# Linear attention in 64x64 matmuls: the second chunk's two heads change halves in the output bank

### Which function is being tuned?

```python
def step(h, inp):                       # per sequence and head; h is 64x64
    q_t, k_t, v_t, a_t = inp            # a = sigmoid(x @ Wg)
    h = a_t[..., None] * h + k_t[..., None] * v_t[..., None, :]
    y_t = jnp.einsum('bhd,bhde->bhe', q_t, h)
    return (h, y_t)
...
y = _layernorm(y, gamma, beta)          # over all 1024 channels
return jnp.einsum('btd,ed->bte', y, Wo)
...
x = x + 0.5 * ffn(_layernorm(x), ...)   # r * (relu(k)**2 @ Wv)
x = x + attn(_layernorm(x), ...)
x = x + 0.5 * ffn(_layernorm(x), ...)
```

### What was edited?

In the output bank of the second chunk (c = 1) the two heads change places: head 0 is written to partitions 64 to 127 and head 1 to partitions 0 to 63. So `from_state` uses the quadrants (0, 0), (64, 64), (0, 64), (64, 0) in turn, where it used (0, 0), (64, 64), (0, 0), (64, 64). `intra` uses (0, 0), (0, 64), (64, 64), (64, 0), where it used (0, 0), (0, 64), (64, 0), (64, 64). ScalarE's square stays one instruction over both chunks, as its sums run over all partitions. Its copy to SBUF becomes three: the first chunk's 128 partitions x 256, and for the second chunk two of 64 partitions x 256 that put each head back to its own partitions.

```diff
+            def y_half(c, hh):
+
+                return hh if c == 0 else 1 - hh
+
...
             def intra(N):
...
-                            i = mm(PY[c][64 * hh:64 * hh + 64, 64 * b:64 * b + 64],
+                            y0 = 64 * y_half(c, hh)
+                            i = mm(PY[c][y0:y0 + 64, 64 * b:64 * b + 64],
                                    V[64 * c:64 * c + 64, v0:v0 + 64], st[N % 2][64 * c:64 * c + 64, s0:s0 + 64],
-                                   start=(b == 0), stop=False, tile_position=(64 * c, 64 * hh))
+                                   start=(b == 0), stop=False, tile_position=(64 * c, y0))
...
             def from_state(N):
...
-                            i = mm(PY[c][r, 64 * b:64 * b + 64], hp[N % 4][r, s0:s0 + 64], q[N % 4][r, t0:t0 + 64],
-                                   start=False, stop=(b == 3), tile_position=(64 * hh, 64 * hh))
+                            y0 = 64 * y_half(c, hh)
+                            i = mm(PY[c][y0:y0 + 64, 64 * b:64 * b + 64], hp[N % 4][r, s0:s0 + 64],
+                                   q[N % 4][r, t0:t0 + 64], start=False, stop=(b == 3),
+                                   tile_position=(64 * hh, y0))
...
             def y_evac(N):
...
-                e.copy(bct(yraw[a % 2][:, tile(j)]), y).then_inc(a_y, 1)
+                out = bct(yraw[a % 2][:, tile(j)])
+                e.copy(out[:, :, 0], y[:, :, 0])
+                for h in range(2):
+                    i = e.copy(out[64 * h:64 * h + 64, :, 1], y[64 - 64 * h:128 - 64 * h, :, 1])
+                i.then_inc(a_y, 1)
```

### What does the profiler show before the change?

One profiled execution on the slowest core, in us unless ns is written; L12 is line 12 of the kernel. 1 busy time (PEld: TensorE's weight loads), 2 busy tenths in 40 slices (PEclk: granted clock), 3 DMA queues, 4 the chain that ended last, 5 costly groups with the idle time before them and its releaser, 6 DMA issues.

```text
span 2632.0 us, 57559 instructions; the slowest of 8 cores (2626.2 to 2632.0 us)
## 1 busy us (share of the span) xinstructions
PE 2564.4 (97%) x19492; PEld 1206.7 (46%) x19750; DVE 2118.4 (80%) x3524; ACT 1266.6 (48%) x2384; POOL 218.1 (8%) x365
## 2 busy tenths in 40 slices
PE   6999999999999999999999999999999999999999
PEld 2444444444444444444444444444444444444444
DVE  5888888888778788788778887878877888888885
ACT  4444444444455555555555555555543444444441
POOL 1000000000001111111111111111110000000000
PEclk9999999999999999999999999999999999999999
DMA  9756897675433333334334433333473545444442
GB/s 161 157 131 157 188 199 144 156 152 141 128 68 76 78 76 87 89 86 92 75 78 78 90 84 91 87 73 77 92 218 117 146 107 144 119 122 145 99 142 97
DMA packets 218478, 305.77 MB, mean 116 GB/s; under 512 B 77904, under 2 KB 127056, under 8 KB 217168
## 3 DMA queue, kind: packets, MB, share of 16 engines
q0 software_dynamic: 79632, 134.26, 26.1%
q1 hardware_dynamic: 138560, 167.81, 22.8%
HBM read 243.32 MB, written 109.05 MB: 134 GB/s over the span
## 4 chain that ended last, share of the span: by engine, by line
PE 94%; issue 2%; DVE 2%; DMA 1%; ACT 1%; DVEq 0%; POOL 0%; ACTq 0%; POOLq 0%
PE P L473 94%; DMA s_W_wkf<-wkf 1%; DVE s_xk L1169 0%; DVE s_tr L1189 0%; DVE s_xres L1200 0%; DVE s_lam L1336 0%; ACT s_kr L904 0%; DVE s_xsq L1132 0%; ACT s_nm L869 0%; DVE s_xr L1173 0%; ACT s_em L980 0%; ACT s_rs L878 0%; ACT s_ep L979 0%; DVE s_st L1384 0%; DVE s_xs L1120 0%
## 5 line engine op out<-in xcount | busy, mean ns | idle before, releaser
L473 PE MATMUL P<-s_xk,s_W_wkf 128*128 128x512 bf16 x2003 | 454.4, 382 | 11.8 <-DMA s_W_wkf<-wkf 6.8
L473 PE MATMUL P<-s_kact,s_W_wvf 128*128 128x512 bf16 x2007 | 446.8, 380 | 4.6 <-DVE s_tr L1189 2.3
L473 PE MATMUL P<-s_xr,s_W_wr 128*128 128x512 bf16 x2006 | 445.5, 379 | 3.2 <-DVE s_xr L1173 0.6
L473 PEld LDWEIGHTS P<-s_xk,s_W_wkf 128*128 128x128 bf16 x2048 | 201.0, 98 | 249.9 <-issue 17.2
L473 PEld LDWEIGHTS P<-s_kact,s_W_wvf 128*128 128x128 bf16 x2048 | 200.5, 98 | 245.4 <-issue 5.7
L473 PEld LDWEIGHTS P<-s_xr,s_W_wr 128*128 128x128 bf16 x2048 | 200.0, 98 | 241.9 <-issue 1.8
L1189 DVE SCALAR_TENSOR_TENSOR s_tr<-P,s_s 128x512 bf16<-128x512 f32 x256 | 167.7, 685 | 124.5 <-PE P L473 123.1
L904 ACT ACTIVATE s_kr<-P 128x512 bf16<-128x512 f32 x256 | 149.1, 594 | 235.3 <-PE P L473 117.1
L473 PE MATMUL P<-s_xn,s_W_wq 128*128 128x512 bf16 x1024 | 242.0, 379 | 1.5 <-DVE s_q L1344 1.5
L911 ACT ACTIVATE s_s<-P 128x512 bf16<-128x512 f32 x256 | 148.6, 597 | 196.3 <-PE P L473 195.7
L473 PE MATMUL P<-s_xn,s_W_wg 128*128 128x512 bf16 x930 | 221.6, 379 | 21.5 <-issue 21.5
(11 more groups left out here) (128 smaller groups left out, 3257.3 us busy)
## 6 DMA issues: line engine op xcount, KB each, us to landing
s_xres<-x SPq DMA_DIRECT2D x64, 1024.0 KB, 8.5
s_xb<-x POOLq DMA_DIRECT2D x96, 512.0 KB, 8.0
x<-s_xres SPq DMA_DIRECT2D x32, 1024.0 KB, 6.7
s_xa<-x POOLq DMA_DIRECT2D x128, 256.0 KB, 3.7
x<-s_xa POOLq DMA_DIRECT2D x128, 256.0 KB, 3.7
o<-s_xres SPq DMA_DIRECT2D x30, 1024.0 KB, 5.2
s_W_wkf<-wkf POOLq DMA_DIRECT2D x1, 2048.0 KB, 22.2
s_W_wr<-wr POOLq DMA_DIRECT2D x1, 2048.0 KB, 34.0
```

Of the source, the lines that this page charges most:

```text
L473: return e.matmul(*args, skip_group_check=True, **kw)
```

### How fast was the old version?

| what | value |
|---|---|
| time, median of 3 runs (lowest to highest) | 2634.14 us (2633.53 to 2634.69) |
| the profiled execution's own time; its span | 2633.55 us; 2632.0 us |
| spans of the eight cores | 2626.2 to 2632.0 us |
| TensorE busy with matmuls | 2564.4 us, 97% |
| TensorE weight loads | 1206.7 us, 46% |
| VectorE busy | 2118.4 us, 80% |
| ScalarE busy | 1266.6 us, 48% |
| GpSimd busy | 218.1 us, 8% |
| chain that ended last: TensorE; issue; VectorE | 94%; 2%; 2% |
| granted TensorE clock | 0.998 to 0.999 on every core |

### What was predicted before the run?

The prediction took TensorE to bound the kernel where the change acts, with nothing added by ScalarE's copies: 2634.1 - 15 = 2619 us, with a range of 2613 to 2627 us.

### Faster or slower?

New time over old: 0.9967, so close to no change.

The changed kernel took 2626.17 us (median of 7 runs) where the kernel before took 2634.69 us (median of 7). The ratio is 0.9967, with a 95% interval of 0.9955 to 0.9978: 8.7 us faster, with 5.8 to 11.9 us by the interval. That is inside the range of 2613 to 2627 us, at its upper end, 7 us above the point forecast of 2619 us. A few runs in which a whole die got a lower clock are left out of every ratio, and of the medians given for the experiments.

A forecast was written before the change was run, and what follows sets the result against it.

The forecast's parts named there:

- TensorE bounds the attention: Attention's 128 turns: the chain that ended last is TensorE for 94% of the span, with the small 64x64 matmuls in it.
- The group takes the pace of the others: Outputs from the state: with four quadrants, their weight loads fall from 0.33 us towards the state products' 0.22 us per block.
- The larger term of the forecast: Busy time of the outputs from the state, 56.3 us against 40.8 us for those inside the chunk: 15.5 us more.
- the new order of quadrants for the outputs inside the chunk: Outputs inside the chunk: the order changes but all four quadrants remain in use, so no effect was expected.
- The change removes 14 to 16 us, in all 128 turns: Attention: 0.11 us in each of 128 turns is 14.1 us, busy time says 15.5 us; the tiles behind start earlier.
- The range: Whole kernel: 2613 to 2627 us; less if the next tile's gap shrinks, more if part of 0.11 us is hidden.
- ScalarE's added copies stay off the path: ScalarE: three copies end at 1315.45, before its next work at about 1315.52, so nothing is added to the path.
- The estimate of 0.39 us for a piece: ScalarE: a 256-column copy, on the line between 0.58 us for 512 columns and 0.19 us for 4.
- The rival that matmuls crossing to the other half would run singly: Head 1's matmuls lose overlap: some 32 us more (0.25 us a turn), 2666 us; slower by over 0.2% got 0.04.

### Why was the prediction right in direction and range, and too high in gain?

The main cause of the gain is shown: the outputs from the state used two of TensorE's four quadrants and now use all four, their matmuls fell from 56.3 to 42.8 us, and five turns of eight became 0.104 us shorter. From the block of turn 3 to that of turn 127, the stretch called the attention below, the gain is 8.9 us (1182.6 to 1173.7 us), where 15 us were forecast for the kernel, because in the other three turns satisfied waits in TensorE's queue, and not the small matmuls, now set when the next tile starts. The Trainium skill, TensorEngine Tiling (Array Packing), Key Properties, says that tiles in different places of the array load weights and multiply in parallel; this trace agrees, with 16 weight loads in 0.23 us in place of 0.33 us.

- *TensorE bounds the attention.* Right: what came off a block came off its turn (0.104 us of both), and 8.9 us off the attention came with 9.2 and 9.4 us off the dies' median spans.
- *The group takes the pace of the others.* Right, and well sized: 0.11 us a turn was forecast from one block's weight loads, and 0.104 us came. The larger term of the forecast, 15.5 us of busy time, was a little too high, as the busy time fell by 13.5 us. That the new order of quadrants for the outputs inside the chunk would change nothing was right too: 40.8 us before and after.
- *The change removes 14 to 16 us, in all 128 turns.* This is the step that failed. The saving was multiplied by all turns, and what stands next in TensorE's queue wasn't read. In turns 1 and 3 of each step of eight the mean of the squares follows the block, with three waits on semaphores ahead of it, all long satisfied. The records of such waits start 0.106 to 0.111 us apart, and the next load came 0.80 us after the block's first load with the slow group and with the fast one. Turn 7 has two waits and gained 0.066 us. With all 16 steps taken as full, 80 x 0.104 + 16 x 0.066 + 32 x 0 = 9.4 us replaces 15 us. The attention became 8.9 us shorter, and 8.7 us were measured by the ratio of the whole times (5.8 to 11.9 us by its interval). With the three waits moved ahead of the block the changed kernel took 2622.4 us, those turns became 0.144 us shorter, and the attention 4.4 us; the same move in the kernel before took 0.041 us off them, and 1.2 us off the attention. With satisfied waits added to the changed kernel until every turn had three, it took 2640.1 us, the attention 13.7 us more, and nothing was left of the gain.
- *The range.* Its upper end of 2627 us allowed for a part of the 0.11 us to be hidden, but behind the end of the group, and not in certain turns behind waits. That 2626.17 us still falls inside it owes as much to luck as to the reasoning.
- *ScalarE's added copies stay off the path.* Right: with the copy put back to one instruction, which leaves two heads on each other's partitions, the kernel took 2627.2 and 2627.4 us, no less than with three. The estimate of 0.39 us for a piece was close to the 0.37 us measured; three pieces took 1.12 us (three times 0.39 us is 1.17 us, where the forecast wrote 1.16). The room was small: 0.14 us were left before the gates, where 0.07 us were forecast.
- *The rival that matmuls crossing to the other half would run singly, for 32 us more.* Matmuls whose input and output lie in different halves overlap nearly as well as the others (42.8 against 40.8 us); nothing of the 32 us appeared.

The Trainium skill, Perfetto Trace Analysis, Identifying Dependency Chains, says that an instruction that waits on several engines may have semaphore instructions put in ahead of it. Here the program itself writes three (`wait_ge`) ahead of the mean of the squares, and the trace has one record for each. The same page, Sequencer-only Instruction, says that the profile reports only the executing part of such an instruction. This trace is in line with it: each record is 0.051 us long, but they start 0.106 to 0.111 us apart, and they count as no engine's busy time. So in the rows this cost is seen only as "issue".

### What carries over to other kernels?

In this kernel a group of short matmuls paid off only down to the time that the engine's queue needed to reach the next tile, and satisfied waits were part of that time (about 0.106 us each, behind a block after which the next tile otherwise starts at 0.67 us). Before multiplying a saving by the number of its places, look at what follows each place, and count the waits in the program there. Where a wait is satisfied early, put it ahead of the short matmuls, right behind long ones, where these three cost nothing.

### What did the runs show of the hardware that was not expected?

- A satisfied wait isn't free on TensorE: the third wait behind the block added 0.106 us. The second showed only 0.026 us (0.666 to 0.692 us). An estimate from the records says why: the next load came 0.076 us after the last wait's start in turns with two and with three waits, so with one wait, at 0.505 us, the queue would have let it start at 0.58 us, and the small matmuls held it until 0.666 us. The Trainium skill, Advanced Engine Details and Errata, Network/Comms, gives 50 to 100 ns for reading a semaphore's value from a sequencer; the spacing here is 0.106 to 0.111 us, just above that; no run shows what the time goes into.
- ScalarE's copy of 64 partitions x 256 columns takes 366 ns, as long as that of 128 x 256 (367 ns), and that of 128 x 512 takes 580 ns, so its time goes by the columns and not by the partitions. The pieces also started 0.37 to 0.38 us apart, one after another, while the copy of 512 columns in the kernel before started 0.49 us after the square though that takes 0.60 us.
- With one wait behind the block, 0.144 us still pass from the last small weight load to the first of the next 128x128 tile (0.151 us in the kernel before). The Trainium skill, TensorEngine Tiling (Array Packing), Key Properties, says that a change of tiling mode drains the engine; no run here isolates this, and it stays open how much of the 0.144 us that is.
